# Output projection in one row of 256 columns, x turned one step later, weight parts one step later, in an attention stage pipelined over sequences

**Trace summary.** One profiled execution on the slowest core, in us unless ns is written; L12 is line 12 of the kernel. 1 busy time (PEld: TensorE's weight loads), 2 busy tenths in 40 slices (PEclk: granted clock), 3 DMA queues, 4 the chain that ended last, 5 costly groups with the idle time before them and its releaser, 6 DMA issues.

```text
span 729.4 us, 13938 instructions
## 1 busy us (share of the span) xinstructions
PE 648.4 (89%) x5392; PEld 524.2 (72%) x5392; DVE 446.0 (61%) x1443; ACT 313.4 (43%) x607; POOL 187.3 (26%) x224
## 2 busy tenths in 40 slices
PE   2887599999999975799989898998967999999998
PEld 1333389999999954476767676676646888888887
DVE  7999945555555535568595876769534544545443
ACT  2121144444444422456456473655442443444442
POOL 7566520000000021223424232341121122222122
PEclk9998889999999986699999999999896999999999
DMA  5354110000000001111122111112200000000000
GB/s 187 99 154 134 36 55 1 1 1 1 1 2 1 1 14 23 33 36 47 38 55 59 44 43 38 47 40 58 49 24 1 9 1 8 8 9 7 8 9 8
DMA packets 20641, 25.36 MB, mean 35 GB/s; under 512 B 2528, under 2 KB 16224, under 8 KB 20320
## 3 DMA queue, kind: packets, MB, share of 16 engines
q1 hardware_dynamic: 20576, 24.47, 11.8%
HBM read 19.75 MB, written 1.05 MB: 29 GB/s over the span
## 4 chain that ended last, share of the span: by engine, by line
PE 64%; DVE 27%; ACT 3%; issue 2%; POOL 2%; DMA 1%; DVEq 0%; ACTq 0%
PE ps L83 17%; PE ps L85 15%; PE ps L84 15%; DVE ps L1348 4%; PE ps L651 4%; PE ps L1087 4%; DVE xn_then_rope L1371 3%; DVE row_max L1345 3%; DVE w_lo L227 3%; DVE mixed_t L377 3%; DVE z L369 3%; PE ps L1031 2%; PE ps L1068 2%; PE ps L1071 2%; PE ps L1048 2%
## 5 line engine op out<-in xcount | busy, mean ns | idle before, releaser
L83 PE MATMUL ps<-w_hi,xt_hi 128*128 128x352 f32 (+4 forms) x368 | 132.9, 361 | 3.0 <-DVE xt_lo L484 1.9
L84 PE MATMUL ps<-w_lo,xt_hi 128*128 128x352 f32 (+4 forms) x368 | 127.1, 345 | 0.0
L85 PE MATMUL ps<-w_hi,xt_lo 128*128 128x352 f32 (+4 forms) x368 | 126.9, 345 | 0.0
L610 ACT ACTIVATE silu_gate<-ps 128x176 f32<-128x176 f32 (+1 forms) x168 | 56.7, 339 | 140.1 <-PE ps L85 139.8
L1345 DVE TENSOR_REDUCE row_max<-ps 128x2 f32<-128x256 f32 x128 | 53.5, 418 | 57.0 <-PE ps L1048 57.0
L1269 ACT ACTIVATE probs<-ps 128x1024 f32<-128x1024 f32 x64 | 65.6, 1025 | 40.5 <-PE ps L1071 39.9
L83 PE MATMUL ps<-w_hi,hidden_t_hi 128*128 128x256 f32 (+1 forms) x272 | 81.9, 301 | 0.0
L83 PEld LDWEIGHTS ps<-w_hi,xt_hi 128*128 128x128 f32 x368 | 70.8, 192 | 10.7 <-DVE xt_lo L484 2.7
L84 PE MATMUL ps<-w_lo,hidden_t_hi 128*128 128x256 f32 (+1 forms) x272 | 76.2, 280 | 0.0
L85 PE MATMUL ps<-w_hi,hidden_t_lo 128*128 128x256 f32 (+1 forms) x272 | 76.2, 280 | 0.0
L85 PEld LDWEIGHTS ps<-w_hi,xt_lo 128*128 128x128 f32 x368 | 71.0, 193 | 6.0
(11 more groups left out here) (170 smaller groups left out, 1353.9 us busy)
## 6 DMA issues: line engine op xcount, KB each, us to landing
w_raw<-in_w_ffn SPq DMA_DIRECT2D x32, 404.0 KB, 3.3
q_blocks<-q_t SPq DMA_DIRECT2D x64, 48.0 KB
toeplitz<-in_toep SPq DMA_DIRECT2D x16, 128.0 KB, 2.1
residual<-in_x SPq DMA_DIRECT2D x2, 512.0 KB, 4.5
ctx_t<-in_ctx_t SPq DMA_DIRECT2D x1, 1024.0 KB, 6.8
wa_raw<-in_w_attn SPq DMA_DIRECT2D x1, 1024.0 KB, 4.7
out<-residual SPq DMA_DIRECT2D x8, 128.0 KB, 1.7
mask_q<-in_mask_q SPq DMA_DIRECT2D x8, 64.0 KB, 2.3
```

Of the source, the lines that this page charges most:

```text
L83: pe.matmul(out, hi, w_hi, start=first, stop=False)
L84: pe.matmul(out, hi, w_lo, start=False, stop=False)
L85: return pe.matmul(out, lo, w_hi, start=False, stop=last)
L610: act.activation(self.silu_of(u), self.parts(u)[0], ACT.Silu).then_inc(self.silu, 1)
```

**Starting point.**

| what | value |
|---|---|
| time, median of 3 runs | 732.52 us (732.32 to 732.59) |
| the profiled execution: its own time, its span | 731.2 us, 729.4 us |
| busy over the span: PE, DVE, ACT, POOL | 648.4, 446.0, 313.4, 187.3 us |
| chain that ended last, by engine | PE 64%, DVE 27%, ACT 3% |
| max_split (L1359) from 380 to 550 us: count, mean, total | 10, 745 ns, 7.5 us |
| the same operation at 462.44 us | 0.18 us |

**Computes.**

```python
q = split_heads(hidden_states @ Wq, q_len)          # 32 heads of 8
k = split_heads(hidden_states @ Wk, q_len)
v = split_heads(hidden_states @ Wv, q_len)
q = q * cos + _rotate_half(q) * sin
k = k * cos + _rotate_half(k) * sin
scores = jnp.einsum('bhqd,bhkd->bhqk', q, k) * inv_sqrt_d + attention_mask
w = jax.nn.softmax(scores, axis=-1)
attn_output = jnp.einsum('bhqk,bhkd->bhqd', w, v)
a_k, a_v = split_heads(adapter @ Wk, L), split_heads(adapter @ Wv, L)
a_scores = jnp.tanh(gate) * jax.nn.softmax(jnp.einsum('bhqd,bhkd->bhqk', q, a_k) * inv_sqrt_d)
attn_output = attn_output + jnp.einsum('bhqk,bhkd->bhqd', a_scores, a_v)
return attn_output @ Wo
...
x = x + jnp.tanh(g_xattn[1]) * _L1_xattn_ref(_layernorm(x, axis=-1), mask, ctx_2048, ...)
```

**Modification.** The output projection of a sequence fills one bank with 256 columns, where it filled two banks with 128 each; its residual is one operation of 256 columns instead of two. The order of fills is one shorter per sequence. TensorE turns x of b + 2 in step 4 between the scores and the values, where it did so at the end of step 3. The two weight parts are rounded in steps 4 and 6 instead of 3 and 5, and GpSimd takes the rest of the first behind the adapter's low part.

```diff
-            FX, FQK, FV, FA, FQT0, FQT1, FKT0, FAT0, FKT1, FAT1, FO0, FO1, FM0, FM1 = range(14)
+            FX, FQK, FV, FA, FQT0, FQT1, FKT0, FAT0, FKT1, FAT1, FO, FM0, FM1 = range(13)
...
                     if b > 0:
-                        order += [(cls.FO0, b - 1), (cls.FO1, b - 1)]
+                        order += [(cls.FO, b - 1)]
...
             def project_out_tensor(self, pe, b):
                 pe.wait_ge(self.ol, b + 1)
-                for half in range(2):
-                    bank = self.fill_ready(pe, self.FO0 + half, b)
-                    at = 3 * C + P * half
-                    for kc in range(KC):
-                        mm = split3(pe, bank[:, 0:P], ot_hi[:, kc, :], ot_lo[:, kc, :],
-                                    wa_hi[:, kc, at:at + P], wa_lo[:, kc, at:at + P], kc == 0, kc == KC - 1)
-                    mm.then_inc(self.mdone, 1)
+                bank = self.fill_ready(pe, self.FO, b)
+                for kc in range(KC):
+                    mm = split3(pe, bank[:, 0:C], ot_hi[:, kc, :], ot_lo[:, kc, :],
+                                wa_hi[:, kc, 3 * C:4 * C], wa_lo[:, kc, 3 * C:4 * C], kc == 0, kc == KC - 1)
+                mm.then_inc(self.mdone, 1)
...
                     for g in range(QUADS):
                         self.sk_tensor(pe, b, par, g)
+                        if g == 4 and front:
+                            self.turn_x_tensor(pe, b + 2)
                         if g > 0:
                             self.pv_tensor(pe, b, par, g - 1)
...
-                        if g == 3 and front:
-                            self.turn_x_tensor(pe, b + 2)
...
-                    self.filled(act, self.FO1, b - 3)
+                    self.filled(act, self.FO, b - 3)
...
-                        if g in (3, 5):
-                            slot = int(g == 5)
-                            split_hi(act, slot, GROUPS // 2 + b + 1, self.next_weights(b, slot))
-                        if g == 3 and front:
+                        if g == 4 and front:
                             self.x_scalar(act, b + 2)
+                            self.adapter_scalar(act, b + 2)
+                        if g == 4:
+                            split_hi(act, 0, GROUPS // 2 + b + 1, self.next_weights(b, 0))
                         if g == 4 and front:
-                            self.adapter_scalar(act, b + 2)
                             self.project_v_scalar(act, b + 2)
...
+                        if g == 6:
+                            split_hi(act, 1, GROUPS // 2 + b + 1, self.next_weights(b, 1))
...
             def residual_vector(self, dve, b):
-                for half in range(2):
-                    bank = self.filled(dve, self.FO0 + half, b)
-                    xs = X[:, b, P * half:P * half + P]
-                    dve.scalar_tensor_tensor(xs, bank[:, 0:P], TG[:, 2:3], xs, ALU.mult, ALU.add
-                                             ).then_inc(self.read(self.FO0 + half, b), 1)
+                bank = self.filled(dve, self.FO, b)
+                dve.scalar_tensor_tensor(X[:, b, :], bank[:, 0:C], TG[:, 2:3], X[:, b, :], ALU.mult, ALU.add
+                                         ).then_inc(self.read(self.FO, b), 1)
...
                     for m in range(8):
+                        if m == 4 and front:
+                            self.x_vector(dve, b + 2)
                         if maxima:
...
-                        if m == 3 and front:
-                            self.x_vector(dve, b + 2)
...
+                    if front:
+                        self.adapter_gpsimd(pool, b + 2)
                     split(0)
                     if front:
-                        self.adapter_gpsimd(pool, b + 2)
                         self.rope_gpsimd(pool, b + 2)
                         self.stack_gpsimd(pool, b + 2)
                     split(1)
```

More of the change, by code:

```diff
@@ L838, in fill_order @@
                         order += [(f, b + 2) for f in front[4:]]
-                return order + [(cls.FO0, NSEQ - 1), (cls.FO1, NSEQ - 1)]
+                return order + [(cls.FO, NSEQ - 1)]
             def __init__(self):
```

**Outcome.** Faster: a run takes 2.8% less time than it did.

| | before | after |
|---|---|---|
| median | 732.45 us (732.32 to 732.59, 4 runs) | 711.8 us (710.41 to 713.66, 4 runs) |
| ratio, 95% interval | | 0.972 [0.9691, 0.9748] |
| span of the profiled execution | 729.4 us | 708.5 us |
| TensorE busy | 648.4 us | 638.1 us |

The kernel became 20.65 us faster, about twice the 11 us that were forecast, and outside the range of 716 to 728 us.

The account below looks back on a forecast made before the run. Attention was taken as bound by turns, VectorE in steps 0 to 4, then mostly TensorE. 2.6 us in five full sequences (13), plus about 2 elsewhere, minus 4: 732.5 - 11 = 721.5 us, range 716 to 728.

Parts of the forecast that it names:

- GpSimd holding VectorE: Ahead of the output projection's operand: moving GpSimd's 1.92 us split behind the output product frees VectorE's max_split, up to 1.07 us.
- Half the matmuls, and one bank fewer: Output product: six matmuls instead of twelve save 0.7 us; x's projection no longer waiting for the residual, another 0.7 to 0.9.
- The turn of x, counted as nothing: Turning x behind the scores removes a wait ahead of a softmax; VectorE sets the end there, so nothing was counted.
- no term for the clock: The forecast's sum for the attention stage held no gain or loss from TensorE's clock.
- I take off 4: 4 us deducted: VectorE takes the lead back; later weight casts and splits crowd ScalarE's steps 4 and 6 and GpSimd's rotary sum.
- the other sequences and the tail: Outside the five full sequences, where fewer of the terms apply: about 2 us of gain.
- The rival that was priced: Second split meets max_split at a sequence's end, query blocks delay next scores: net 2 us per sequence lost, 737 us; slower 0.05.

**Why the direction was right and the size wrong.**

**The measured cause.** The gain of 20.7 us (20.9 us between the profiled spans, which are divided here) has two parts. The first, 14.7 us, is shorter work and shorter waits at one joint of the attention, from VectorE's operand of the output projection to x's projection. At full clock all three parts of the change together shorten each of five full sequences (those with both an output projection and the projections of a later sequence) from 31.35 to 29.01 us, 11.7 us in all, and the seventh by 1.9 us; the first and eighth sequences and the tail make 1.1 us. The second part, 6.2 us, is three stretches in which TensorE ran at half clock (1.2 instead of 2.4 GHz) and which were not there after: 1.54 and 1.55 us in two full sequences, and 3.13 us in the seventh. This last is read from the kernel with only GpSimd's order of two operations changed, whose seventh sequence had the same delay ahead of the output product but no slow stretch, and took 24.98 instead of 28.11 us. Two steps of the forecast failed, and both made it too low: the clock was priced at nothing, and 4 us were taken off without a row behind them. The clock is the larger: with its 6.2 us added back the kernel would take about 718 us, inside the range of 716 to 728.

**GpSimd holding VectorE: right.** The prediction said that a 1.9 us subtraction on GpSimd held VectorE's small operation (max_split) from 0.18 to 1.25 us, up to 1.07 us directly ahead of the operand. With nothing but GpSimd's two operations exchanged it took 0.18 us in the full sequences, which became 0.5 us shorter, and with the weight parts alone moved it took 182 ns in the mean, and a full sequence 0.77 us less. The missing 0.3 us is TensorE: it had work of its own until 0.61 us before it took up the output product, so an earlier operand was worth that idle time and little more. The Trainium skill, "SBUF — State Buffer", section "Who interferes with whom", says that the two engines share a pair of ports, that when VectorE works in a mode that takes both its pairs, whichever of the two operations is issued first keeps the shared pair to its end, and the other is blocked wholly; `tensor_scalar` is named among the operations of VectorE that can enter such a mode. No trace here shows the mode. The times agree: the blocked operation began 0.71 us after the subtraction (475.50 against 474.79 us) and ended 0.04 us behind it (476.75 against 476.71).

**Half the matmuls, and one bank fewer: right.** Counted were 0.7 us for the product and 0.7 to 0.9 us for the wait on the residual. The stretch from the output product's start to x's projection fell from 2.27 to 0.81 us, and the product alone made a full sequence 1.28 us shorter, a little under the 1.4 to 1.6 us counted.

**The turn of x, counted as nothing: too low in company, too high alone.** On top of the other two it brings 0.3 us per full sequence. With the weight parts left as they were it brings nothing at full clock and costs through the clock: alone it made the kernel 7.4 us slower (740.12 against 732.68 us; 6.0 us in the profiled executions, counted from the stage's first exponential).

**The first step that failed: no term for the clock.** The sum had none, and 6.2 us of the gain were the clock's. The page before hardly showed it: its row of the granted clock has one digit of 8 among the 9s late in the stage, while windows of 1 us read 0.50 in three places. The rows that the forecast used show TensorE idle twice at the joint, for 0.61 and 0.71 us, and in two of five full sequences the clock fell there. The Trainium skill, "TensorE: Matmul & The Clock Gate", section "What's actually happening", says that half clock is the default and that activity releases the gate; here the clock fell behind idle time, and with all three parts, where the longest idle ahead of the output product was 0.19 us, it stayed at full speed through all eight sequences. That the shorter idle times are what kept the clock up is argued and not shown, since each kernel was traced in one execution only, and which of several sequences with the same idle times is hit these runs do not explain. The counts are: 2 of 5 full sequences with 0.61 us ahead of the output product and 0.71 us behind it (before); 0 of 5 with only the first of these (product alone); 0 of 5, twice, with only the second, then 0.63 us (weight parts alone, GpSimd's order alone); 2 of 5 with 1.23 us ahead and none behind (product and turn of x); 5 of 5 with 1.23 us ahead and up to 0.71 us behind (turn of x alone). In the seventh sequence, with 1.54 us ahead, it fell in four of five kernels: not in the one with only GpSimd's order changed. The kernels in which x is not turned later have 1.18 us of idle besides, some 3 us before the output product, with or without a fall.

**The second step that failed: "I take off 4".** The deduction for VectorE taking the lead back and for crowded ScalarE and GpSimd had no row behind it. The full sequences lost 2.34 us each where 2.6 us was counted without the deduction, so 0.3 us was owed, 1.3 us in all and not 4; the other sequences and the tail gave 3.0 us at full clock where 2 were counted. The second cast in step 6 made one gap between exponentials 0.37 us longer and the next 0.36 us shorter. Without the deduction the sum is 15 us, and the gain at full clock was 14.7 us.

**The rival that was priced** (a second collision at a sequence's end, late query blocks, 737 us) did not come: max_split's mean is 182 ns after, and its longest 183 ns. The late query blocks did not show either: behind a full sequence the first exponential follows the last of the one before by 3.03 us, where it was 3.39. A neighbour of it did when only GpSimd's order was changed: the second weight load was released later, ScalarE's cast in step 5 waited 1.62 us for it, and the turns of q waited behind that cast, which cost 0.27 us per full sequence. With the cast one step later, as in the change, this cost is gone.

**What to carry to other kernels.**

Where two engines hand the lead to one another, look at the joint for everything that delays it, also small operations stretched by another engine: an operation that takes 0.18 us at one place and 1.25 us at another, and ends with GpSimd's, is the sign. An idle time of TensorE can cost more than its length when the granted clock dips behind it, and a row of 40 slices can hide the dip: compare the same step over all sequences, look at windows of 1 us where they differ, and price the dips as a term of their own. And a wait moved from one place to another is harmless only where it is not added to a second one: the turn of x was worth 1.5 us with both others in place (five times 0.3) and cost 7.4 us without either.

**What was not expected of the hardware.**

With the same instructions and the same idle times TensorE's clock fell in some sequences of one execution and not in others (before, in the second and fifth of the eight, at 1.55 us each, and not in the third, fourth and sixth). With 1.23 us of idle ahead of an output product of twelve matmuls it fell in all five full sequences of the profiled execution, at 1.3 to 2.6 us a sequence; ahead of one of six matmuls it fell in two of five. In the seventh sequence a half-clock stretch cost 3.13 us, more than all of what the change removed there from the work itself (1.9 us).
